# Four stage heads of a twelve-stage decoder kernel on one core: the order of a bias addition, of the first row loads, of one-hot rows and squares, and of the first key scaling

### What does this kernel compute?

```python
x = x + _L0_attn_ref(_layernorm(x), ...)   # stage 0: memory trained by gradient steps over 8 chunks
x = x + _L0_xattn_ref(ctx, _layernorm(x))  # stage 1
...
x = x + _L1_ffn_ref(_layernorm(x), ...)    # stage 5: 32 experts, top 4, and a shared expert
x = x + _L2_attn_ref(_layernorm(x), ...)   # stage 6: block-quantized attention
...
x = x + _L2_ffn_ref(_layernorm(x), ...)    # stage 8
...
x = x + _L3_xattn_ref(_layernorm(x), ctx, patch_lens, ...)  # stage 10
x = x + _L3_ffn_ref(_layernorm(x), ...)    # stage 11

# stage 0, per chunk of 64 tokens: the three sums and the keys
alpha, theta, eta = (sigmoid(xf @ w.T) ...)      # xf: the 64*256 values of a chunk
k = rmsnorm(silu(xc @ wk_w.T), k_norm_w)
# stage 10: patch embeddings normed, a decaying scan, then each token takes the row of its patch
h_patch = rmsnorm(patch_embeds, g_init)
bidx = cumsum(patch_lens) - 1; boundary_mask[bidx] = 1
plug = clip(cumsum(boundary_mask) - 1, 0, plen - 1)
out = scan(h_patch)[plug] + rmsnorm(embeds, g_res) @ W_in.T + b_in
# stage 11
h = relu(x @ w1 + b1);  out = h @ w2 + b2
```

### What was edited?

- Stage 0: sums of tiles 6 and 7 (six operations) stand behind the scaling of the first keys.
- Stage 5: SP waits for "scat" and "erow" together, issues the loads of slot rows 0 to 4, and only then the weights of stage 6.
- Stages 8 and 10: the one-hot rows of batch 0 are written at the end of `patch_ends_dve`; the squares of batch k+1 stand at the end of the second half of step k.
- Stage 11: the bias additions stand behind units 7, 15, 23 and 27 in POOL's count of units from 0, in place of units 0, 1, 2 and 3.
- Nine counts of filler matmuls change or are new.

```diff
 WARM = {
...
-    ("kn", 0): 16, ("y4", 0): 28, ("x2", 0): 23, ("otc", 0): 16, ("xn", 11, 3): 7
+    ("kn", 0): 18, ("y4", 0): 34, ("x2", 0): 20, ("otc", 0): 18, ("xn", 11, 3): 16
+    ("xn", 2, 3): 10, ("lf",): 4, ("xn", 0, 3): 5,
...
             l1_experts(28, EXPERTS)
-            waits(SP, ("scat", NT - 1, 3))
-            if after(5) is not None:
-                weights(after(5))
-            waits(SP, ("erow",))
+            waits(SP, ("scat", NT - 1, 3), ("erow",))
             for j in range(TILES):
...
                     *SP.sig(f"xg{j % 5}", j, by=16))
+                if j == 4 and after(5) is not None:
+                    weights(after(5))
...
         def add_b2():
             waits(G, ("w11",))
-            for g in groups(11):
+            for n, g in enumerate(groups(11)):
+                yield from pause(7 if n == 0 else 7 if n < 3 else 3)
                 waits(G, ("xn", 11, g))
...
         def patch_ends_dve(c):
...
             V.wait_ge(*V.last())
+            waits(V, ("ctxin",))
+            marked_rows(c, 0)
+
+        def marked_rows(c, b):
+            be, oh = c["be"], c["OH"][b % 2]
+            if b >= 2:
+                waits(V, ("hits", b - 2))
+            for h in range(2):
+                V.e.tensor_scalar(oh[:, h, :], C["iota"], be[:, b, h, 0:1], None, ALU.is_equal).then_inc(*V.step())
+            V.wait_ge(*V.last())
+            for h in range(2):
+                V.e.scalar_tensor_tensor(oh[:, h, :], C["iota"], be[:, b, h, 1:2], oh[:, h, :], ALU.is_equal,
+                                         ALU.add).then_inc(*(V.sig("oh", b) if h else V.step()))
+
+        def context_squares(c, b):
+            for t in range(2 * b, 2 * b + 2):
+                V.e.tensor_tensor_reduce(out=c["junk"], in0=c["CX"][:, t, :], in1=c["CX"][:, t, :], scale=1.0, scalar=0.0,
+                                         op0=ALU.mult, op1=ALU.add, accum_out=c["ss2"][:, t:t + 1]).then_inc(
+                    *(V.sig("ss2", b) if t % 2 else V.step()))
+                V.wait_ge(*V.last())
...
-                if k < B:
-                    b, oh = k, c["OH"][k % 2]
...
+                if 0 < k < B:
+                    marked_rows(c, k)
+                if k == 0:
+                    context_squares(c, 0)
                 yield
...
+                if k + 1 < B:
+                    context_squares(c, k + 1)
                 yield
...
             for n in range(4):
                 next(first)
-                for t in range(2 * n, 2 * n + 2):
+                for t in range(2 * n, 2 * n + 2 if n < 3 else 2 * n):
                     sums_dve(c, t)
...
             finish(first)
-            for t in range(8, 12):
+            for t in range(6, 12):
                 sums_dve(c, t)
```

More of the change, by code:

```diff
@@ L104 @@
 WARM = {
-    ("xn", 0, 0): 27, ("idle", "start"): 2, ("kn", 0): 16, ("dy", 0): 7, ("ktc", 1): 2, ("ktc", 2): 2, ("ktc", 3): 6,
+    ("xn", 0, 0): 27, ("idle", "start"): 2, ("kn", 0): 18, ("dy", 0): 7, ("ktc", 1): 2, ("ktc", 2): 2, ("ktc", 3): 6,
     ("qn", 1): 5, ("idle", 0): 8, ("exp", 1, 0, 0): 5, ("exp", 1, 1, 0): 5, ("exp", 1, 14, 3): 3, ("ob", 1, 6): 3,
@@ L109 @@
     ("exp", 4, 11, 0): 7, ("exp", 4, 16, 1): 2, ("exp", 4, 18, 0): 2, ("xn", 5, 1): 5, ("exp", 4, 26, 0): 2,
-    ("exp", 4, 30, 0): 7, ("xn", 5, 3): 2, ("y4", 0): 28, ("y4", 5): 3, ("y4", 6): 9, ("y4", 7): 9, ("x2", 0): 23,
-    ("x2", 2): 4, ("e6", 0): 4, ("ptc", 0): 2, ("qk", 1): 3, ("otc", 0): 16, ("e6", 3): 2, ("x2", 7): 12,
+    ("exp", 4, 30, 0): 7, ("xn", 5, 3): 2, ("y4", 0): 34, ("y4", 5): 3, ("y4", 6): 9, ("y4", 7): 9, ("x2", 0): 20,
+    ("x2", 2): 4, ("e6", 0): 4, ("ptc", 0): 2, ("qk", 1): 3, ("otc", 0): 18, ("e6", 3): 2, ("x2", 7): 12,
     ("e6", 5): 3, ("ob6", 5): 12, ("otc", 5): 2, ("exp", 7, 0, 0): 8, ("exp", 7, 1, 0): 2, ("exp", 7, 3, 0): 9,
     ("exp", 7, 11, 1): 2, ("exp", 7, 15, 0): 7, ("xn", 9, 1): 3, ("xn", 9, 2): 11, ("ob", 9, 0): 2, ("o", 9, 6): 3,
-    ("ob", 9, 7): 2, ("obT", 9, 7): 3, ("idle", 9): 4, ("sel", 2): 4, ("xn", 11, 3): 7, ("x16", ("dense", 11), 1): 6,
+    ("ob", 9, 7): 2, ("obT", 9, 7): 3, ("idle", 9): 4, ("sel", 2): 4, ("xn", 11, 3): 16, ("x16", ("dense", 11), 1): 6,
+    ("xn", 2, 3): 10, ("lf",): 4, ("xn", 0, 3): 5,
 }
```

### Where does the old version spend its time?

How to read it: one execution, slowest core, us unless ns; L and a number is a source line. 1 busy time by engine, 2 the same in 40 slices (tenths; PEclk the granted TensorE clock), 3 DMA queues, 4 the chain that set the end, 5 groups by cost and what they waited for, 6 DMA issues and landing times.

```text
span 2178.9 us, 35878 instructions
## 1 busy us (share of the span) xinstructions
PE 1956.9 (90%) x12426; PEld 1320.2 (61%) x12426; DVE 1473.6 (68%) x4642; ACT 1120.1 (51%) x2813; POOL 748.5 (34%) x767
## 2 busy tenths in 40 slices
PE   7988889999899999988888999878898798999889
PEld 4555456776555655456546778656665466666646
DVE  7655546555475557787774876699698875777663
ACT  3333333766433233397743565678588333777332
POOL 3222124200122222245543565476353432011253
PEclk9999999999999999999999999999999999999999
DMA  8999800200100002101134445400140100000100
GB/s 290 329 333 347 264 17 13 100 20 1 63 1 1 1 1 95 37 24 46 55 151 152 141 144 152 167 1 1 33 164 25 39 1 16 2 2 2 42 1 39
DMA packets 40738, 180.57 MB, mean 83 GB/s; under 512 B 6864, under 2 KB 24528, under 8 KB 37168
## 3 DMA queue, kind: packets, MB, share of 16 engines
q1 hardware_dynamic: 32928, 157.17, 21.2%
q0 software_dynamic: 7632, 21.11, 2.8%
HBM read 155.06 MB, written 98.89 MB: 117 GB/s over the span
## 4 chain that ended last, share of the span: by engine, by line
PE 59%; DVE 23%; ACT 9%; issue 4%; POOL 3%; DMA 1%; DVEq 0%; POOLq 0%; another core or an unknown queue 0%; SPq 0%; ACTq 0%
PE ps L247 39%; PE ps L851 4%; ACT BIG L935 4%; PE ps L836 3%; PE ps L2244 3%; DVE BIG L895 3%; ACT BIG L356 2%; PE ps L870 2%; DVE XN L304 2%; PE ps L315 1%; PE ps L2256 1%; DVE SML L288 1%; PE ps L321 1%; DVE SML L3136 1%; DVE BIG L3570 1%
## 5 line engine op out<-in xcount | busy, mean ns | idle before, releaser
L247 PE MATMUL ps<-BIG 128*128 128x256 f16 (+2 forms) x1616 | 328.5, 352 | 15.1 <-DVE BIG L2938 6.5
L935 ACT ACTIVATE BIG<-BIG,SML 128x256 f32<-128x256 f32 (+1 forms) x768 | 315.8, 485 | 24.2 <-DVE SML L895 24.2
L247 PEld LDWEIGHTS ps<-BIG 128*128 128x128 f16 (+1 forms) x1616 | 217.1, 136 | 106.4 <-issue 64.7
L356 ACT ACTIVATE BIG<-ps 128x512 f32<-128x512 f32 (+1 forms) x336 | 176.0, 562 | 143.0 <-PE ps L851 131.3
L851 PE MATMUL ps<-CST,BIG 128*128 128x128 f32 x1408 | 210.2, 282 | 42.9 <-ACT BIG L935 24.6
L743 POOL TENSOR_TENSOR BIG<-BIG 128x512 f16<-128x512 f32 x120 | 141.6, 1182 | 262.8 <-ACT BIG L677 235.5
L851 PEld LDWEIGHTS ps<-CST,BIG 128*128 128x128 f32 x1408 | 155.1, 142 | 115.1 <-issue 59.2
L895 DVE CUSTOM_DVE_ANT_0 BIG<-ps,BIG 128x256 f32<-128x256 f32 x512 | 181.1, 420 | 32.0 <-PE ps L836 28.0
L247 PE MATMUL ps<-XN,BIG 128*128 128x512 f16 x864 | 196.6, 383 | 3.1 <-DVE BIG L464 1.7
L251 POOL TENSOR_SCALAR SML<-SML 128x4 f32<-128x4 f32 (+1 forms) x92 | 24.5, 267 | 456.0 <-DVE SML L291 185.0
L247 PE MATMUL ps<-WA,BIG 128*128 128x256 f16 (+1 forms) x832 | 158.7, 322 | 3.6 <-ACT BIG L3472 3.6
(11 more groups left out here) (429 smaller groups left out, 3874.2 us busy)
## 6 DMA issues: line engine op xcount, KB each, us to landing
slots<-in_zeros SPq DMA_DIRECT2D x28, 2640.0 KB, 65.4
WA<-slots SPq DMA_DIRECT2D x95, 132.0 KB
BIG<-spread SPq DMA_DIRECT2D x16, 512.0 KB, 5.9
BIG<-in_l0e SPq DMA_DIRECT2D x8, 768.0 KB, 8.4
BIG<-in_l1e SPq DMA_DIRECT2D x1, 4224.0 KB
BIG<-in_ctxT SPq DMA_DIRECT2D x8, 512.0 KB, 6.7
BIG<-in_ctxT SPq DMA_DIRECT2D x16, 256.0 KB, 3.1
BIG<-in_ctx SPq DMA_DIRECT2D x16, 256.0 KB, 3.4
```

Of the source, the lines that this page charges most:

```text
L247: m = T.e.matmul(ps, l, r, start=i == 0, stop=i == len(pairs) - 1)
L356: return q.e.activation(o, i, ACT.Copy) if q is A else q.e.tensor_copy(o, i)
L935: A.e.activation(s[:, q, 0:kn[q]], s[:, q, 0:kn[q]], ACT.Exp, bias=mx[:, q:q + 1], scale=-1.0, accum_out=c["SUM"][b % 2][:, at_sum:at_sum ...
```

### How fast was the old version?

| | |
|---|---|
| median of 3 executions | 2179.94 us |
| lowest and highest | 2177.16, 2185.57 us |
| the profiled execution's own time | 2180.7 us |
| span of its instructions | 2178.9 us |
| mean granted TensorE clock | 0.979 |

### Faster or slower?

New time over old: 0.9936, so faster.

The changed kernel ran in 2164.77 us (median of 6, 2162.99 to 2166.62) beside 2178.55 for the kernel before on the same chip: a ratio of 0.9936, 95% interval 0.9921 to 0.9951, so 13.8 us less. A second comparison on another occasion gave 2165.33, ratio 0.9929 (0.9910 to 0.9948). The profiled execution took 2166.62, its span 2164.8, its mean granted clock 0.985.

What follows compares the result with a forecast made beforehand. PE was taken to bound it (59% of the chain). Terms 2.1 + 4.8 + 0.65 + 0 + 7.0 = 14.55 off 2180.7 gave 2166.15, less 0.76 for the median: 2165.4 us, range 2160.5 to 2173.0.

Steps and rivals of the forecast that it cites:

- Stage 0: Head of stage 0: key scaling starts sooner with six sums moved behind it; 2.1 us gained, bounds 1.0 and 2.8.
- Stage 5: Head of stage 5: slot rows land before PE is free, so PE starts 3.8 sooner; 4.8 us gained with the clock.
- the bound of 5.5: Head of stage 5: upper bound of the predicted gain in us; the lower was 2.8, all that DVE waited.
- a term for the clock: Stage 5: without the gap the first tile need not run at half clock, worth 0.9 and 0.2 us.
- The rival about the sixth load: Stage 5: load 5 queues behind the weights, PE waits, the stage gives nothing; 2170.2 us, chance 0.08.
- Fillers: Three fewer filler matmuls ahead of x2, on the chain, gain 0.65 us; other added ones hidden in PE's idle time, 0.
- Stages 8 and 10: DVE sets the stretch and its work is only moved: 0 us, bounds a gain of 0.8 and a loss of 1.5.
- The rival of the squares: Stage 8: moved squares meet POOL's subtractions, 0.98 us more each; with all 16, 2181.1 us; chance 0.04.
- Stage 11: Later additions free DVE's last normalization and end PE's long wait; 7.0 us gained, 5.5 to 7.6, or 8.6 without delay.
- the ring: Stage 11 units' row: POOL's first addition of 2.34 ahead of unit 8 makes units 10 and 11 0.8 to 2.9 late.
- The clock, which the prediction took to stay: Stage 11: full clock kept over a PE gap under 2 us, so turn and 12 matmuls gain 1.0+2.4.
- the three signs of being wrong: Clock falls in the shorter gaps too, load 5 is waited for, or stage 8 gains or loses more than 1.5 us.

Runs made afterwards that it cites:

- A_quarters: Changed kernel with stage 11's additions behind units 0 to 3 and seven fillers as before, each addition cut in four; 2172.7 us, one run.
- u_B: Changed kernel with the weights of stage 6 issued ahead of the slot rows again, fillers kept; 2171.7 us, ratio 0.9966 to before.
- A_warm7: Changed kernel with 7 in place of 16 fillers ahead of the last normalization of stage 11; 2167.8 us, one run.
- x2_23: Changed kernel with 23 fillers ahead of x2, as before the change, in place of 20; 2160.2 us, one run.
- u_D: Changed kernel with sums of tiles 6 and 7 ahead of the first key scaling again and 16 fillers there; 2166.6 us, ratio 0.9945 to before.
- after2: The changed kernel run once more, unaltered, beside later runs on the same chip; 2165.3 us, ratio 0.9929 to before.

### Why was the prediction right, point by point?

**Stage 0** was predicted at 2.1 and gave 2.1 on average (0.8 to 3.0). The steps are in the trace at the times given: scaling to 38.46, DVE free at 48.81, four products in a row. That the average meets the number is in part luck: the executions fall into two groups by the clock, 2.6 to 3.0 and 0.8 to 1.6, and the sum had no term for the clock here.

**Stage 5** was predicted at 4.8 (its terms add up to 4.9) and gave 4.6. PE starts without a wait, as said. By positions the start came 4.1 sooner and the full clock behind it gave 1.7 more, in each of the ten executions: 5.7 by 1195 us, above the bound of 5.5. Then 0.2 to 3.0 of it was lost by 1300 us. So here too the number is in part luck, a term for the clock that was too small (1.1) beside a loss that the sum left out. The rival about the sixth load was half true: it happens, in three of ten traces, where PE waits 0.5 to 0.9 and the stretch gives 3.6 on average in place of 5.0; it does not take the whole gain. The order in a queue that the Trainium skill states ("DMA: Bandwidth & Descriptors", "Queues, rings and completion order") agrees: with the weights 15 loads later the wait went along with them.

**Fillers** were predicted at 0.65, since "x2" lies on the chain of before. That step failed: with three fewer, PE waits longer for ACT at its next turn, by 0.25 to 0.52 at the like clock, and nothing of the rest shows by positions. The chain names what was last, not by how much; here the next one was less than 0.65 behind. (The counts that change are eight in all, not nine.)

**Stages 8 and 10** were predicted at 0 and lost 0.9 by positions, within the bounds given. Half of it is the four fillers, which the prediction had priced at 0.9 and then set off against idle time of DVE that did not take them. That DVE sets this stretch was right: the wait of 3.6 went to 0.79 and nothing came of it. The rival of the squares did not occur on the squares, the longest of which took 0.693; it is the normalization behind them that now meets one subtraction more (3.04 in place of 2.21).

**Stage 11** was predicted at 7.0 and gave 8.9. Up to the begin of the units' row the steps hold: this row was to begin 8.6 sooner. The step that failed is the ring: the addition ahead of unit 8 was to hold PE back by 1 to 3. It does delay POOL, and with it ACT, in the timeline of the changed kernel (the relu of unit 10, counted from 0):

```profile
2094.12 0.78 ACT L655 ACTIVATE BIG<-ps,SML 128x512 f32<-128x512 f32 x1 [2.48 <-POOL BIG L744]
```

But PE needs the place of unit 10's product again only for unit 14, four units on by the code. At its own pace, 1.3 a unit from 2087.74, it comes there at 2095.5; the relu was done at 2094.90. So the delay ended 0.6 short of PE, and the row of 48 takes 10.52 as before. The mechanism is real, as A_quarters shows, where an addition stands behind each of four units in a row and PE waits 2.55; for one addition in eight units it was put too large. The clock, which the prediction took to stay, stayed behind the turn in all of the nine kernels with this part but u_B.

So the total of 14.55 is right partly by luck: 1.9 too little in stage 11 met 0.9 and 0.65 too much elsewhere. The parts were off by up to 2, in both directions, and their averages lay within their bounds but for the fillers and the upper end of stage 11 (8.6). Two of the three signs of being wrong that the prediction named came in some executions: the sixth load (load 5) was waited for in three of ten, and the clock fell behind a wait of 1.99 in stage 11 of u_B (below).

### What carries over to other kernels?

A POOL operation on SBUF data held up the DVE instruction that met it until it was done (1.41 for 0.42 in stage 0, 7.09 for four of 1.38 in all in stage 11). Put a long one where DVE has no work that PE waits for; cutting it in pieces gave DVE back most of that, but cost POOL more time, and PE then waited for POOL's units. A filler or a wait on the chain is only worth the distance to what comes second, so look one step behind it, at the wait of the same engine's next instruction. And where whole times vary by more than a part is worth, compare positions of the same instruction across one stretch, and read the granted clock of both traces over that stretch before calling the difference the work of an order.

### What did the runs show of the hardware that was not expected?

**Idle time and clock.** In stage 11 PE kept its full clock over 3.40 us of idle time (A_warm7) and had half of it behind 4.88 and 7.53. In stage 5, u_B had half clock behind 3.19 (its L2245 above: 1.94 for four, where the same took 1.03 two tiles later). And with the 16 fillers in place, the same code of stage 11 fell to half clock in one execution and not in another, behind waits of the same length: u_B and then x2_23, at the turn that follows the last normalization.

```profile
2086.30 1.88 PE L316 MATMUL ps<-CST,XN 128*128 128x128 f32 x8 [1.99 <-DVE XN L305]
```

```profile
2076.54 1.09 PE L316 MATMUL ps<-CST,XN 128*128 128x128 f32 x8 [2.00 <-DVE XN L305]
```

In u_B the 12 matmuls behind this turn took 3.69 where they took 2.75 in x2_23. So the length of a wait alone did not tell whether the clock would fall, and fillers ahead of it did not rule it out.

**Dips that move.** The clock also falls in stretches where PE has much to do and no long wait is new, in other places in each execution of the same code. The windows view (us, busy of five engines, granted clock, DMA) of the kernel before and then of the changed kernel, of the same two pieces of work around the fillers of x2 (some 8 us sooner in the changed one):

```profile
1405.14:1413.14 8.00, 7.09 (x26) 4.83 (x27) 7.70 (x21) 3.44 (x10) 5.08 (x7) 0.79 0.00 0
...
1425.14:1431.14 6.00, 3.60 (x18) 2.25 (x16) 5.69 (x17) 2.78 (x9) 5.20 (x6) 1.00 0.00 0
```

```profile
1396.91:1404.91 8.00, 5.40 (x25) 3.93 (x26) 7.65 (x26) 3.91 (x12) 4.86 (x8) 1.00 0.00 0
...
1416.91:1422.91 6.00, 4.12 (x12) 2.94 (x12) 5.66 (x13) 3.88 (x13) 4.98 (x6) 0.72 0.00 0
```

0.79 and 1.00 in one, 1.00 and 0.72 in the other. Of 8 us at 0.79 up to 1.7 are lost, as much of 6 at 0.72. By positions, the stretch from 600 to 1150 us (the experts of stage 2 to the begin of stage 5), which the change does not touch, moved by up to 4.0 against the trace of before (0.1 in the changed kernel, 3.8 in u_B and u_D, 4.0 in A_warm7). The whole times of the changed kernel spread by 6.6 (after2), so this is a large part of it, and more than two of the four parts are worth.
